# An attention block: earlier upsampling additions and one row sum moved behind a subtraction

### What does this kernel compute?

```python
def forward(x, ...):                       # x: 4 x 256 x 128 x 128, float32
    shortcut = x
    out = bilinear_resize(x, H // 2, W // 2)
    out = relu(bn(conv1x1(out, conv1_w), bn1_s, bn1_b))
    out = att(out, ...)                    # q, k: 32 channels, v: 256; 4096 x 4096 softmax
    out = relu(bn(out, bn2_s, bn2_b))
    out = bn(conv1x1(out, conv2_w), bn3_s, bn3_b)
    out = bilinear_resize(out, H, W)
    return relu(out + shortcut)
def att(x, ...):
    energy = einsum('bdi,bdj->bij', q, k)
    return gamma * einsum('bcj,bij->bci', v, softmax(energy)) + x
```

### Which lines change?

GpSimd's wait for the next chunk's rows (`y_rdy` of `g * 2`) is taken from piece j = 3 and left only at j = 5, which exists in the last chunk alone; pieces 1 and 3 wait for the `bn3` of one chunk before (`g * 2 - 2`). The four additions of piece 3 go from steps 28, 28, 29, 29 to 24, 25, 28, 29, in all chunks but the last of an image. In a chunk's last step VectorE does the subtraction for the next chunk's second step before the row sum of the last query tile and the scaling that hangs on it, instead of behind them.

```diff
@@ GpSimd, blk
                     if j in ups:
-                        if j == 3:
+                        if j in (1, 3):
+                            pool.wait_ge(y_rdy, g * 2 - 2)
+                        if j == 5:
                             pool.wait_ge(y_rdy, g * 2)
@@ VectorE, blk
                     if t == JT - 1:
-                        for it in range(IT):
+                        for it in range(IT - 1):
                             row_sum(g, it)
+                    if t + 2 < JT or more:
+                        low_parts(s0 + (t + 2), (t + 2) % JT)
+                    if t == JT - 1:
+                        row_sum(g, IT - 1)
                         dve.wait_ge(rl_rdy, g * IT + IT)
                         ops.tensor_scalar(osb[:, IT - 1, :], acc[IT - 1][:, 0:C], rl[:, IT - 1:IT], None,
                                           ALU.mult).then_inc(acc_out_v, 1)
-                    if t + 2 < JT or more:
-                        low_parts(s0 + (t + 2), (t + 2) % JT)
@@ schedule
-T_ADD = ((4, 5, 6, 8), (12, 13, 14, 16), (18, 20, 21, 22), (28, 28, 29, 29))
+T_ADD = ((4, 5, 6, 8), (12, 13, 14, 16), (18, 20, 21, 22), (24, 25, 28, 29))
```

### What did one profiled run look like?

One profiled execution on the slowest core, in us unless ns is written; L12 is line 12 of the kernel. 1 busy time (PEld: TensorE's weight loads), 2 busy tenths in 40 slices (PEclk: granted clock), 3 DMA queues, 4 the chain that ended last, 5 costly groups with the idle time before them and its releaser, 6 DMA issues.

```text
span 2515.2 us, 48184 instructions
## 1 busy us (share of the span) xinstructions
PE 2304.0 (92%) x15914; PEld 1640.0 (65%) x15914; DVE 1845.6 (73%) x3403; ACT 1807.3 (72%) x3361; POOL 1603.2 (64%) x1537
## 2 busy tenths in 40 slices
PE   4699999999989999999989999999999999999981
PEld 2277777777467777777737777777746777777760
DVE  7856577776777777777686777777676777777779
ACT  5457777777547777887747788877754778877862
POOL 7870088888328888888824888888840444444475
PEclk8999999999999999999999999999999999999995
DMA  6330022222102222222201222222300111111133
GB/s 208 109 93 1 1 76 100 100 93 105 46 26 84 101 100 101 100 92 100 102 17 43 101 101 100 101 100 98 111 26 12 67 66 67 60 66 67 67 101 134
DMA packets 59129, 204.11 MB, mean 81 GB/s; under 512 B 8736, under 2 KB 9824, under 8 KB 58976
## 3 DMA queue, kind: packets, MB, share of 16 engines
q1 hardware_dynamic: 40544, 135.26, 16.8%
q10 hardware_dynamic: 18432, 67.12, 6.5%
HBM read 135.24 MB, written 67.11 MB: 80 GB/s over the span
## 4 chain that ended last, share of the span: by engine, by line
PE 71%; DVE 18%; issue 5%; ACT 4%; DMA 1%; SPq 1%; POOL 1%; DVEq 0%; ACTq 0%; POOLq 0%
PE acc L1056 14%; PE acc L1058 14%; PE acc L1057 14%; PE et L934 8%; PE emx L922 5%; PE wrk L954 4%; PE acc L982 4%; DVE xres L725 4%; DVE xres L722 3%; DVE pl L695 2%; PE wrk L922 2%; ACT above L434 2%; PE acc L974 2%; DVE mx L667 1%; PE wrk L946 1%
## 5 line engine op out<-in xcount | busy, mean ns | idle before, releaser
L1056 PE MATMUL acc<-vh,ph 128*128 128x257 f16 x4096 | 1120.7, 274 | 21.5 <-DVE pl L695 20.1
L1058 PE MATMUL acc<-vh,pl 128*128 128x257 f16 x4096 | 1116.4, 273 | 0.0
L1057 PE MATMUL acc<-vl,ph 128*128 128x256 f16 x4096 | 1111.1, 271 | 0.0
L695 DVE TENSOR_TENSOR pl<-et,ph 128x512 f16<-128x512 f32 x1024 | 702.2, 686 | 140.1 <-ACT et L426 135.8
L425 ACT ACTIVATE ph<-et 128x512 f16<-128x512 f32 x1024 | 610.2, 596 | 259.3 <-PE et L934 256.2
L426 ACT ACTIVATE et<-et 128x512 f32<-128x512 f32 x1024 | 609.1, 595 | 0.0
L1057 PEld LDWEIGHTS acc<-vl,ph 128*128 128x128 f16 x4096 | 401.0, 98 | 274.8 <-issue 20.5
L1056 PEld LDWEIGHTS acc<-vh,ph 128*128 128x128 f16 x4096 | 400.3, 98 | 95.5 <-DVE pl L695 26.7
L1058 PEld LDWEIGHTS acc<-vh,pl 128*128 128x128 f16 x4096 | 395.5, 97 | 56.2
L934 PE MATMUL et<-qs,ks 98*128 (+1 forms) x1024 | 390.3, 381 | 30.4 <-DVE pl L695 30.3
L335 POOL TENSOR_TENSOR rd<-win 128x320 f32<-128x320 f32 x124 | 119.4, 963 | 443.1 <-ACT win L457 343.0
(11 more groups left out here) (130 smaller groups left out, 2826.5 us busy)
## 6 DMA issues: line engine op xcount, KB each, us to landing
xres<-in_x SPq DMA_DIRECT2D x146, 512.0 KB, 4.5
out<-xres ACTq DMA_DIRECT2D x128, 512.0 KB, 2.6
xin<-in_x SPq DMA_DIRECT2D x110, 512.0 KB, 3.7
osb<-in_L_conv_conv_w SPq DMA_DIRECT2D x1, 256.0 KB, 7.5
osb<-in_L_conv_v_w SPq DMA_DIRECT2D x1, 256.0 KB, 7.5
hbuf<-in_L_conv_conv_w SPq DMA_DIRECT2D x1, 256.0 KB, 7.4
ident<-identity SPq DMA_DIRECT2D x1, 64.0 KB, 7.6
uw<-up_weights SPq DMA_DIRECT2D x1, 64.0 KB, 2.5
```

The lines of the kernel that those rows point to most:

```text
L695: ops.tensor_tensor(pl[:, t % 4, :], et[t % 2][:, :], ph[:, t % 4, :], ALU.subtract).then_inc(pl_rdy, 1)
L1056: mm(acc[it][:, 0:C + 1], ph[:, tt % 4, pt], vh[:, tt, 0:C + 1], start=tt == 0, stop=False)
L1057: mm(acc[it][:, 0:C], ph[:, tt % 4, pt], vl[:, tt, :], start=False, stop=False)
L1058: last = mm(acc[it][:, 0:C + 1], pl[:, tt % 4, pt], vh[:, tt, 0:C + 1], start=False, stop=tt == JT - 1)
```

### How fast was the old version?

| what | value |
|---|---|
| profiled execution's own time / its span | 2517.04 us / 2515.2 us |
| TensorE (PE) busy | 2304.0 us (92%) |
| VectorE (DVE) busy | 1845.6 us (73%) |
| ScalarE (ACT) busy | 1807.3 us (72%) |
| GpSimd (POOL) busy | 1603.2 us (64%) |
| chain that ended last: PE / DVE / issue / ACT | 71% / 18% / 5% / 4% |
| PE score products waiting for `pl` of VectorE, whole span | 30.3 us in 55 waits |
| PE output products waiting for `pl` of VectorE, whole span | 20.1 us in 20 waits |
| granted TensorE clock, mean over the span | 0.976 |
| granted clock from 1127.2 to 1191.4 us, one chunk | 1.00 |

### What was predicted before the run?

TensorE was taken as the limit, except where VectorE's subtraction comes late. Waits of 1.75 us removed less a new 0.8 us wait give 0.95 us a chunk, over 26 chunks 25 us: 2492 us, range 2478 to 2509 us.

### Faster or slower?

Faster: a run takes 1.2% less time than it did.

| what | before | after |
|---|---|---|
| median, us | 2518.27 (2513.71 to 2520.03, 4 runs) | 2487.08 (2485.19 to 2489.59, 4 runs) |
| ratio to before | 1 | 0.9878, 95% interval 0.9863 to 0.9893 |
| profiled execution's own time / span, us | 2517.04 / 2515.2 | 2487.43 / 2485.6 |
| PE waiting for `pl`, score products | 30.3 us, 55 waits | 28.8 us, 26 waits |
| PE waiting for `pl`, output products | 20.1 us, 20 waits | 0.9 us, 1 wait |

A forecast was written before the change was run, and what follows sets the result against it.

The forecast's parts named there:

- The three waits go, 1.75 us a chunk.: At a chunk's end, TensorE's waits before the last two fused steps and two score products all go: 1.75 us.
- The third wait: TensorE's wait before the next chunk's first score product, 0.39 us, from the subtraction behind the last row sum and scaling.
- GpSimd can supply the piece in time.: GpSimd starts about when its 5.40 us wait began and ends near 1177 us, before step 24's addition at 1178.9 us.
- the 1.9 us reckoned: Margin between GpSimd's piece ending near 1177 us and step 24's addition coming up at 1178.9 us.
- About 0.8 us are free ahead of the subtraction.: Before the subtraction of 1181.28 us, VectorE idles about 0.5 us and the subtraction ends 0.3 us early: some 0.8 us.
- Two additions take 1.6 us, so the new wait is 0.8 us.: Moved additions before that subtraction take 1.2 us alone, up to 2.47 us beside GpSimd; at 1.6 us, 0.8 us wait.
- Net 0.95 us in 26 chunks.: 1.75 less 0.8 us a chunk, in seven of eight chunks in each of four images, less the first two: 25 us.

### Why was the prediction right?

The main cause of the 31 us: three waits of TensorE for VectorE's subtraction at each chunk's end are gone, which saves 2.35 us in most chunks (2.22 us in the last image's), and a new wait before the score product of step 27 takes back 1.68 us of it in the 18 chunks in which GpSimd works beside the two moved additions, and about 0.3 us in 8 others. The prediction had both, the waits that go and the new one, and their sum as 25 us, which gives 2492 us (2478 to 2509); measured were 2487.08 us, a ratio of 0.9878 (0.9863 to 0.9893).

- *The three waits go, 1.75 us a chunk.* They went, but in most chunks they were worth 2.35 us. The prediction added up the idle times that the timeline shows at one chunk's end (0.98, 0.38 and 0.39 us), and two things made that sum too small. The third wait was 0.49 us in most chunks. And the spacing of the score products fell by 1.15, 0.55 and 0.65 us, each some 0.16 us more than the idle time: consecutive output products overlap by 0.16 us (0.27 us long, 0.11 us apart), and a wait loses that as well.
- *GpSimd can supply the piece in time.* It did, with 0.7 us to spare (the piece ended at 1169.24 us, the addition began at 1169.95); the 1.9 us reckoned were too many, in part because the piece now took 8.2 us where before it took 7.2. GpSimd's earlier start by itself gave 3 us (2515.17 against 2517.99 us).
- *About 0.8 us are free ahead of the subtraction.* The additions took 2.57 us of VectorE's time from start to next start and the wait was 1.52 us, so 1.05 us were free; in the last image 1.20 and 0.15 us say the same.
- *Two additions take 1.6 us, so the new wait is 0.8 us.* This term was mis-sized. In 18 chunks the additions began while a GpSimd operation ran and took 1.06 and 1.66 us (2.57 us from start to next start, above even the 2.47 us that the prediction named as the most), and the new wait cost 1.68 us; in the last image, where GpSimd has no input to shrink, and in one chunk of the first they took 0.69 us each and the wait cost about 0.3 us. That the additions wait for GpSimd was shown by making GpSimd hold its shrinking piece until both were done: they took 0.69 us everywhere, the wait fell from 1.52 to 0.16 us and the kernel to 2461.14 us. One price for all chunks was wrong. The Trainium skill, page "SBUF — State Buffer", section "Who interferes with whom", says that a VectorE instruction with two SBUF inputs contends with a GpSimd instruction that reads SBUF. The traces agree: these additions, with both inputs in SBUF, went from 0.69 to 1.66 us, while the subtractions and pair maxima beside GpSimd, with one input in PSUM, stayed at 0.67 to 0.69 us.
- *Net 0.95 us in 26 chunks.* It was 0.67 us in 18 and about 1.9 us in 8, 1.05 us on average. That this comes so near was luck: on average the new wait cost 1.26 us, not 0.8, and the waits that went gave 2.31 us, not 1.75. Two terms were too small by about the same, and they stand in the sum with opposite signs.
- *What each part gave.* The additions and GpSimd's wait without the row sum's move gave 13 us (2504.82 us), chiefly in the chunks without a collision: a middle chunk of the second image stayed at 64.19 us against 64.17. The row sum's move on top gave the other 18 us; alone it gave 9 (2508.66 us), since there an addition in step 8 fell beside a GpSimd operation (0.68 to 1.18 us) and delayed ScalarE's relu and with it TensorE.

### What carries over to other kernels?

Before moving VectorE work into a free stretch, read what GpSimd does in that stretch, and price operations with two inputs in on-chip memory at their collided length there; a wait that holds the engine with slack back (GpSimd, 3.27 us a chunk) can be worth more than the move itself, here 26 us beyond the 31. Take what a TensorE wait costs from the spacing of its products on either side rather than from the idle time shown, which was some 0.16 us short at each wait here. And parts of a change that touch the same engines don't add: 9 and 13 us alone made 31 us together.

### What did the runs show of the hardware?

A colliding addition did not slow down in proportion: it ended a fixed 0.54 us after the GpSimd operation that was running when it began, so it took 1.06 us when 0.52 us of that operation were left and 1.66 us when 1.12 us were left. The whole trace of the changed kernel bears this out: 235 additions began with at least 0.15 us of a GpSimd operation left, and 234 of them ended 0.54 to 0.56 us after it. GpSimd's multiplication that began during the first addition took 1.37 us instead of the 1.04 us that it took where GpSimd was held back, so either side can be the one that waits. The same page and section of the Trainium skill say that the order of issue decides who blocks. The two cases fit it: the additions waited for an operation begun before them, the multiplication for an addition begun before it.
